# Cutting the one-hot look-ups of a graph kernel into parts, and its last sweep put on 128 partitions

## What was changed

In the paired sweeps a look-up is cut into its five chunks. Comparisons and matmuls of one chunk or two are put at each pair by two plans, `made` and `used`, up to `every` pairs ahead. The parts of a look-up stand between the turning of the next pair and the turning back of this one; at a looked-up pair they stand behind the turning back. All look-ups use a PSUM bank of their own (`ps[3]`).

The last sweep gets a function of its own, `sweep_max`: pairs on 128 partitions, every fourth looked up in parts in `ps[5]`, the second matrix of the layer as a 128 x 128 block diagonal `w3d`, the destination's rows turned by plain matmuls into either half of one bank, the relu in place in a ring of three. At the place where the two halves of the edges meet, a start value is made before the sweep, and the tail takes the maximum with the seam's row.

```diff
+            made = {3: {2: (0, 1), 0: (2, 3), 1: (4,)}, 4: {3: (0, 1), 0: (2,), 1: (3,), 2: (4,)}}.get(every)
+            used = {3: {2: (0,), 0: (1, 2), 1: (3, 4)}, 4: {3: (0,), 0: (1,), 1: (2,), 2: (3, 4)}}.get(every)
...
-                    def look_up(i, u):
+                    def look_up(i, u, c):
...
-                        bank = ps[3] if scale else ps[u % 2]
-                        for c in range(CHUNKS):
-                            wait_for(pe, onehot_up, group(onehot_up, i, u // every, c, CHUNKS))
-                            for k in range(CHUNK):
...
+                        gated(pe, onehot_up, group(onehot_up, i, u // every, c, CHUNKS))
+                        for k in range(CHUNK):
+                            for t in range(3):
+                                for h in range(2):
+                                    last = pe.matmul(ps[3][h * D:(h + 1) * D, :], pieces[:, c * CHUNK + k, t, :],
+                                                     onehot[:, c % OHR, k, h * BLK:(h + 1) * BLK],
...
                     def body(i, u, left):
                         if scale and is_look(u):
                             apply_kinds(i, u)
-                        if left:
+                        if left and not is_look(u + 1):
                             turn(i, u + 1)
+                        if not is_look(u):
+                            parts_at(used, i, u, left, look_up)
                         wait_for(pe, scanned, through(scanned, i, u + 1, per))
...
+                        if is_look(u):
+                            parts_at(used, i, u, left, look_up)
...
+        def sweep_max(table, idx_dram, look, every, pieces):
...
+            per, full = BODY, 16 * 2 * CPB
...
+            made = {2: (0, 1), 3: (2,), 0: (3,), 1: (4,)}
+            used = {2: (0,), 3: (1,), 0: (2,), 1: (3, 4)}
...
+                    def turn_spread(i, u):
...
+                        for c in range(CPB):
+                            for h in range(2):
+                                last = pe.matmul(ps[3][h * D:(h + 1) * D, c:BLK:CPB], EX2[:, u % 3, h, c * RW:c * RW + D],
+                                                 ident[:, :], start=True, stop=True)
...
+                    def body(i, u, left):
+                        wait_for(pe, relued, through(relued, i, u + 1))
+                        gated(pe, scanned, through(scanned, i, u))
+                        pe.matmul(ps[4][:, :], w3d[:, :], sums[:, u % 3, :], start=True, stop=True).then_inc(mixed, 1)
+                        if left > 1:
+                            turn_spread(i, u + 2)
+                            if not is_look(u + 2):
+                                turn(i, u + 2)
+                        if not first(i, u):
+                            turn_back(i, u - 1)
+                        parts_at(used, i, u, left, look_up)
...
+                    def body(i, u, left):
+                        parts_at(made, i, u, left, match)
+                        if not first(i, u):
+                            reduce_runs(i, u - 1)
+                        if left:
+                            spread_over(i, u + 1)
+                            join(i, u + 1)
...
-        sweep("max", tab_d, A["src_it"])
+        sweep_max(tab_d, A["src_pair"], rn, 4, spare_pieces)
```

More of the change, by code:

```diff
@@ L148, in build @@
         hold = sb("hold", [128, FLAGS, BLK], BF16)
-        cap = work[0:D, 1024:1024 + FLAGS * BLK // 2].bitcast(BF16).rearrange("p (s e) -> p s e", e=BLK)
         held = work[0:RW, 2560:2560 + 2 * BLK].rearrange("p (s e) -> p s e", e=BLK)
         prod = work[0:RW, 3584:3584 + 2 * BLK].rearrange("p (s e) -> p s e", e=BLK)
-        act_sb = work[0:D, 4608:4608 + 2 * BLK].rearrange("p (s e) -> p s e", e=BLK)
         run = sb("run", [128, 2, BLK])
@@ L160, in build @@
         wq = sb("wq", [D, D]); wk = sb("wk", [D, 3, D]); m2 = sb("m2", [D, RW])
-        w3 = sb("w3", [D, 2 * D]); w3t = sb("w3t", [D, 2, D]); w3b = sb("w3b", [D, D]); w3bt = sb("w3bt", [D, D])
+        w3 = sb("w3", [D, 2 * D]); w3t = sb("w3t", [D, 2, D]); w3b = sb("w3b", [D, D]); w3d = sb("w3d", [128, 128])
         emb = sb("emb", [4, D]); embT = sb("embT", [D, 4]); relT = sb("relT", [D, R8]); rid = sb("rid", [4, 1], I32)
@@ L664, in sweep @@
         def sweep(kind, table, idx_dram, scale=False, side={}):
-            spread = kind in ("score", "max")
+            spread = kind == "score"
             W = RW if kind == "score" else D
@@ L675, in sweep @@
             flags_read = held_up if kind == "score" else scanned
-            n_flags = 32 if kind == "max" else 16
             with nc.Block() as block:
@@ L690, in body @@
                         sp.dma_start(hold[0:W, u % FLAGS, :], seg_bcast(hold_d, b, W)).then_inc(flag_in[u % FLAGS], 16)
-                        if kind == "max":
-                            sp.dma_start(cap[:, u % FLAGS, :], seg_bcast(cap_d, b, D)).then_inc(flag_in[u % FLAGS], 16)
                         if spread:
@@ L760, in body @@
                                 turn_gathered(i, u + 1)
[L761 to L772, removed]
                         else:
@@ L776, in body @@
                             turn_back(i, u)
[L777 to L780, removed]
+                    if spread:
+                        turn_spread(0, 0)
+                    turn_gathered(0, 0)
                     all_blocks(pe, body, side.get("tensor"))
@@ L786, in spread_over @@
                         s = flag_in[u % FLAGS]
-                        wait_for(v, s, landed(s, i, u, FLAGS, n_flags))
+                        wait_for(v, s, landed(s, i, u, FLAGS, 16))
                         wait_for(v, heldt, through(heldt, i, u + 1))
@@ L810, in join @@
                         wait_for(v, held_up, through(held_up, i, u + 1))
-                        used = mixed if kind == "score" else relued
-                        wait_for(v, used, through(used, i, u - 1))
+                        wait_for(v, mixed, through(mixed, i, u - 1))
                         v.tensor_tensor(prod[0:W, u % 2, :], ps[u % 2][0:W, :], held[0:W, u % 2, :], op).then_inc(joined, 1)
                     def reduce_runs(i, u):
[L816 to L823, removed]
+                        wait_for(v, turned_, through(turned_, i, u + 1))
+                        s = flag_in[u % FLAGS]
+                        wait_for(v, s, landed(s, i, u, FLAGS))
+                        flag, val, ops = hold[0:D, u % FLAGS, :], ps[u % 2][0:D, :], (ALU.mult, ALU.add)
                         wait_for(v, scanned, through(scanned, i, u))
@@ L834, in body @@
                                 spread_over(i, u + 1)
-                        elif kind == "max":
-                            if not first(i, u):
-                                reduce_runs(i, u - 1)
-                            if left:
[L839 to L842, removed]
                         else:
@@ L850, in _ @@
                         spread_over(0, 0)
-                    if kind == "max":
-                        join(0, 0, ALU.add)
                     if scale:
@@ L858, in _ @@
                 def _(a):
[L859 to L862, removed]
                     def store_runs(i, u):
@@ L883, in body @@
                                         ).then_inc(stored[u % 4], 16)
[L884 to L890, removed]
                         else:
                             store_runs(i, u)
-                    if kind == "max":
-                        relu(0, 0)
                     all_blocks(a, body, side.get("scalar"))
             for s, on in ((turned_, True), (scaled, scale or kind == "score"), (scanned, kind != "score"),
-                          (heldt, spread), (held_up, spread), (joined, spread), (relued, kind == "max"),
+                          (heldt, spread), (held_up, spread), (joined, spread),
                           (mixed, spread), (backt, kind != "score"), (copied, True)):
@@ L903, in sweep @@
                 sent[s.num] += 16 * len(range(j, -(-NBP // GRP), 3))
-            for ring, by in ((flag_in, n_flags), (spread_in, 16 * spread), (gathered, 16 * CPB), (stored, 16),
+            for ring, by in ((flag_in, 16), (spread_in, 16 * spread), (gathered, 16 * CPB), (stored, 16),
                               (msg_out, 16 * (kind == "score"))):
@@ L953, in sweep_pairs, with parts_at @@
             n_look = per // every if every else 0
+            made = {3: {2: (0, 1), 0: (2, 3), 1: (4,)}, 4: {3: (0, 1), 0: (2,), 1: (3,), 2: (4,)}}.get(every)
+            used = {3: {2: (0,), 0: (1, 2), 1: (3, 4)}, 4: {3: (0,), 0: (1,), 1: (2,), 2: (3, 4)}}.get(every)
             def group(s, i, l, c, per_look):
                 return i * (n_look * per_look) + (sent[s.num] + l * per_look + c + 1)
+            def parts_at(plan, i, u, left, do):
+                away = every - 1 - u % every or every
+                if left >= away:
+                    j = u + away
+                    for c in plan[u % every]:
+                        do(i + j // per, j % per, c)
```

(66 more changed lines are left out.)

185 lines of the change are left out of this document (added).

## The program it belongs to

```python
def _gin_aggregate(x, src, dst):              # layer 0, twice
    return x + segment_sum(x[src], dst)
# layer 1, twice: msg = (x @ W[etype])[src] * norm[seg]; segment_sum(msg, dst)
# layer 2: attention scores of each edge, softmax within each run, weighted sum
# layer 3 (the last sweep):
    xi = x[dst]; xj = x[src]
    h = relu(concatenate([xi, xj - xi], -1) @ W1.T + b1)
    e = h @ W2.T + b2
    agg = segment_max(e, dst)
    return where(isneginf(agg), 0.0, agg)
```

## Baseline

| what | value |
|---|---|
| median of 3 runs | 6679.1 us (6677.42 to 6685.39) |
| the profiled execution's own time | 6676.5 us |
| its span | 6674.8 us |
| mean granted TensorE clock | 0.709 |
| TensorE, VectorE, GpSimd, ScalarE busy | 70%, 62%, 62%, 16% |
| gathers of the paired sweeps (L1010) | 2368, 970 ns each |
| gathers of the score and last sweeps (L716) | 1616, 955 ns each |
| comparisons (L1102) | 2700, 740 ns each |
| look-up matmuls (L1029) | 11250 + 4950 |

### Its profile

One profiled execution on the slowest core, in us unless ns is written; L12 is line 12 of the kernel. 1 busy time (PEld: TensorE's weight loads), 2 busy tenths in 40 slices (PEclk: granted clock), 3 DMA queues, 4 the chain that ended last, 5 costly groups with the idle time before them and its releaser, 6 DMA issues. The chain is left out here.

```text
span 6674.8 us, 93840 instructions
## 1 busy us (share of the span) xinstructions
PE 4703.3 (70%) x25732; PEld 2386.7 (36%) x25732; DVE 4144.2 (62%) x5449; ACT 1050.9 (16%) x2570; POOL 4156.6 (62%) x4319
## 2 busy tenths in 40 slices
PE   4686585777775767765767674667777364999996
PEld 2343242444443334333333342222222252333332
DVE  6888875677755666654666662444444686666665
ACT  0000001000012222222222221111111121222221
POOL 5566544777747756536756533777777136777776
PEclk9888786888867888886888885555555585555555
DMA  5454241444425444424544433545454393444443
GB/s 113 112 153 116 80 107 44 86 87 92 84 66 108 104 96 102 94 61 102 107 98 98 96 73 100 127 115 131 127 130 128 81 303 90 111 111 111 110 111 86
DMA packets 813392, 709.50 MB, mean 106 GB/s; under 512 B 327091, under 2 KB 708038, under 8 KB 809036
## 3 DMA queue, kind: packets, MB, share of 16 engines
q1 hardware_dynamic: 370760, 307.07, 17.7%
q0 software_dynamic: 163392, 179.39, 15.7%
q10 hardware_dynamic: 279092, 221.24, 10.2%
HBM read 458.15 MB, written 248.73 MB: 106 GB/s over the span
## 5 line engine op out<-in xcount | busy, mean ns | idle before, releaser
L1010 POOL DMA_INDIRECT G<-tab_d,idx x2368 | 2295.9, 970 | 1342.0 <-issue 767.7
L1102 DVE TENSOR_SCALAR work<-ps,node_no 125x1024 bf16<-125x1024 int16 x2700 | 1816.6, 740 | 791.1 <-PE ps L1029 788.6
L716 POOL DMA_INDIRECT G<-tab_d,idx x1616 | 1544.0, 955 | 520.3 <-issue 488.6
L1029 PE MATMUL ps<-work,PB 125*64 125x512 bf16 x11250 | 1328.0, 400 | 0.0
L1029 PEld LDWEIGHTS ps<-work,PB 125*64 125x64 bf16 x11250 | 649.9, 116 | 666.9 <-issue 142.8
L1163 ACT ACTIVATE O<-ps 128x512 f32<-128x512 f32 x404 | 241.3, 597 | 3020.8 <-PE ps L1065 2958.9
L813 DVE TENSOR_TENSOR work<-ps,work 76x512 f32<-76x512 f32 (+1 forms) x404 | 276.6, 685 | 624.0 <-PE ps L740 583.6
L1133 DVE TENSOR_TENSOR_SCAN run<-hold,run,ps 128x512 f32<-128x512 bf16 x404 | 513.6, 1271 | 234.0 <-PE ps L1039 198.7
L740 PE MATMUL ps<-ident,G 128*76 128x128 f32 (+1 forms) x1616 | 417.0, 413 | 330.8 <-DMA G<-tab_d,idx 256.2
L1065 PE MATMUL ps<-ident,run 128*128 128x128 f32 x1616 | 355.7, 357 | 406.6 <-DVE run L1133 397.5
L1029 PE MATMUL ps<-work,node_tiles 125*64 125x512 bf16 x4950 | 596.7, 407 | 0.0
(11 more groups left out here) (282 smaller groups left out, 3406.5 us busy)
## 6 DMA issues: line engine op xcount, KB each, us to landing
scan_d<-O ACTq DMA_DIRECT2D x505, 256.0 KB
G<-tab_d,idx POOLq DMA_INDIRECT x3984
work<-spread_d SPq DMA_DIRECT2D x404, 152.0 KB
hold<-hold_d SPq DMA_DIRECT2D x404, 128.0 KB
PC<-norm_d SPq DMA_DIRECT2D x68, 512.0 KB
spread_d<-PC ACTq DMA_DIRECT2D x28, 1152.0 KB
msg_d<-G ACTq DMA_DIRECT2D x202, 128.0 KB, 2.3
G<-msg_d SPq DMA_DIRECT2D x101, 256.0 KB, 7.6
```

The costliest lines, as they stand in the source:

```text
L716: g.indirect_dma_start(G[:, u, c, 0:width], None, table, bass.IndirectOffsetOnAxis(ap=idx[:, u // GRP, q:q + 1], axis=0)).then_inc(gathere ...
L1010: g.indirect_dma_start(GP[:, slot(u), c, h, :], None, table, bass.IndirectOffsetOnAxis(ap=idx[:, u // 2 % 3, q:q + 1], axis=0)).then_inc(g ...
L1029: last = pe.matmul(bank[h * D:(h + 1) * D, :], pieces[:, c * CHUNK + k, t, :], onehot[:, c % OHR, k, h * BLK:(h + 1) * BLK], start=c + k + ...
L1102: ins = v.tensor_scalar(onehot[:, c % OHR, k, :], src_ps.bitcast(I16), node_no[0:NP, n:n + 1], None, ALU.is_equal)
```

## Forecast, written ahead of the run

The bound differs by sweep: GpSimd in the second, serial look-up waits in the third and fourth, three close engines in the changed last sweep. 6679 - 260 - 50 - 125 + 15 = 6260 us, range 6110 to 6430.

## Measured

New time over old: 1.003, so close to no change.

The changed kernel takes 6701.2 us (6691.78 to 6703.57, seven runs) against 6679.1 us: a ratio of 1.003 with a 95% interval of 1.0018 to 1.0041. It is slower by 0.3%, where 6260 us was forecast, and lies outside the stated range of 6110 to 6430. The profiled execution has a span of 6701.2 us, against 6674.8, and its mean granted clock rose from 0.709 to 0.775.

A forecast was written before the change was run, and what follows sets the result against it.

The forecast's parts named there:

- the serial time: Third and fourth sweeps: waits around one-piece look-ups (17.49 us on TensorE), claimed to go once look-ups are cut into parts.
- 32 us for four pairs: Third and fourth sweeps: four pairs fall from 38 us to 32, about 130 us less in each sweep.
- VectorE's wait of 8.16 us: Third and fourth sweeps: VectorE's next comparison waits 8.16 us for the look-up, counted as serial time that parts remove.
- GpSimd's wait for indices: Third and fourth sweeps: GpSimd waits 7.94 us for indices behind unturned blocks, counted as serial time that parts remove.
- 50 us less were forecast for the first: First sweep: nearer to VectorE's limit than the third and fourth, so only 50 us taken as gain.
- next to nothing for the second: Second sweep: bound by GpSimd, 80 gathers in 100 us at 1.25 us each, so parts bring next to nothing.
- the 35 us for four pairs: Last sweep: with three engines close, four pairs take 35 us, about 885 us in place of 1010, 125 less.
- the 28 to 33 reckoned for any one engine: Last sweep, four pairs: GpSimd 30 us, VectorE 31, TensorE 28 to 33.
- a longer tail: Last sweep: the longer tail, with one more seam, takes back 15 us.
- The way to a slower kernel: Last sweep: clock stays at 0.50, four pairs take some 55 us, not 40; 380 us more, near 6740; slower: chance 0.07.

## Afterwards

### Why the prediction was wrong

**The main cause.** In the third and fourth sweeps the change lets VectorE make two chunks of comparisons for the next look-up, 6.7 us, ahead of sorting the present look-up by kind. Only the first can run beside the present look-up: the second waits for that look-up's end, since its last part reads the buffer. The second chunk delays the sorting by 3.4 us in each of 50 groups of four pairs, and while TensorE waits, 5.34 us instead of 2.05, its granted clock falls from 1.00 to 0.50, so that the products behind take 6.7 us instead of 3.7. With the sorting put between the two chunks, and nothing else changed, the kernel took 6391.2 us instead of 6701.2. With that order put into the kernel before, look-ups whole, it took 6943.5 us instead of 6677.3. So the cause is shown both by taking it out and by putting it in.

**The two halves of it.** With TensorE kept busy during the wait by 48 matmuls that nobody reads, and the late sorting left as it was, the kernel took 6555.9 us. So of the 310 us the clock makes 145, and the wait itself the other 165, which is what the timelines say: 5.34 - 2.05 = 3.3 us in each of 50 groups.

**The step that failed.** The forecast said that with look-ups in parts the serial time goes, since TensorE (70 of 100 us) and VectorE (63) leave room, and took 32 us for four pairs where there were 38, 130 us less in each of the two sweeps. That is an argument from shares. It did not follow what each engine does next in its own order around the looked-up pair, where look-up, sorting, products and scan hang on each other. Four pairs took 40 us (994.6 us / 25) and not 32; the two sweeps took 59.5 and 74.4 us more and not 130 less. In the stretch from 2600 to 2700 us TensorE was busy for 73 us in 100 and VectorE for 58: the room was there all along and was not used. The program alone would have told it: the plan puts chunks 0 and 1 at the looked-up pair, and the call stands above the sorting.

**A wait that was read as a cost.** The forecast named VectorE's wait of 8.16 us for the look-up as part of the serial time to be won. That wait is 7.82 us in the changed kernel and still 7.51 us in the version that is 310 us faster. There the chunk behind it ends 0.2 us after the look-up, whose end the sorting has to await in any case, so an earlier start would have brought next to nothing. GpSimd's wait for indices did move with the time of four pairs: 7.94 us before, 11.31 us after, and at most 4.9 us in 400 us of the faster version.

**What parts are worth when nothing else is in the way.** With the sorting in time the two sweeps took 848.9 and 847.0 us against 935: 86 and 88 us less each, two thirds of the 130 forecast. Four pairs then take 34 us, not 32. That kernel, at 6391.2 us, would have lain in the stated range. Its timeline shows one place where time is still lost, which the forecast did not name: once in four pairs TensorE waits about 3.6 us for ScalarE, which scales the gathered rows, and its clock falls again (0.86, then 0.50), so that the next 30 look-up matmuls take 5.1 to 5.4 us where others take 3.43. Three groups in a row look so, and the kernel before has such waits too (3.75 and 3.60 us in one group of its third sweep); no run tried to remove them.

```profile
2303.49 3.43 PE L991 MATMUL ps<-work,PB 125*64 125x512 bf16 x30
...
2311.20 1.08 PE L1013 MATMUL ps<-ident,GS 128*128 128x128 f32 x4 [3.60 <-ACT GS L1109]
...
2312.22 5.41 PE L991 MATMUL ps<-work,PB 125*64 125x512 bf16 x30
```

**The first two sweeps.** 50 us less were forecast for the first and next to nothing for the second; they gave 20.6 and 12.6. The direction was right and the first term too large. VectorE, named as the limit of the first sweep, was busy for 85 us in 100 there before (700 to 800 us) and 87 after, which fits; no run tested it.

**The last sweep.** The forecast had 1010 us before and 885 after; by the scans it took 1001.8 and then 877.7. The saving, 125 us, was right to 1 us, which is partly luck: both ends were 7 to 8 us too high, and the 35 us for four pairs were chosen above the 28 to 33 reckoned for any one engine. The reason held: four pairs took 35.1 us with TensorE busy for 86 us of 100 and VectorE for 82, and no engine full. A new wait shows on its timeline, TensorE idle for 4.81 us once in four pairs until the scan (L1340, at 6005.68) is done, which stands behind two chunks of comparisons; no run tried to remove it.

```profile
6005.68 1.27 DVE L1340 TENSOR_TENSOR_SCAN run<-PC,run,ps 128x512 f32<-128x512 bf16 x1
...
6007.10 2.05 PE L1270 MATMUL ps<-PC,w3d 128*128 128x512 f32 x2 [4.81 <-DVE run L1340]
...
6016.18 1.12 PE L1270 MATMUL ps<-PC,w3d 128*128 128x512 f32 x2
```

**The cost ahead of the last sweep.** The forecast had 15 us for a longer tail. The tail grew by 3.1 us, and the way from the fourth sweep to the last sweep's first scan by 30.4 us, which was not in the sum. Some 26 us of that lie between the last piece of the table's making and the first scan (34.1 us before, 60.3 after), so the last sweep with its start and its tail gained 91 us and not 124. The start of the kernel and the gaps between the other sweeps added 16 us more. The changed kernel's timeline ahead of the first scan shows four chunks of comparisons in a row (13.26 us), a fifth, and two subtractions of 1.8 us (one shown) that split the table:

```profile
5749.67 1.80 DVE L1298 TENSOR_TENSOR PA<-node_tiles,PB 125x1600 f32<-125x1600 f32 x1
...
5757.92 13.26 DVE L1316 TENSOR_SCALAR work<-ps,node_no 125x1024 bf16<-125x1024 int16 x20
...
5773.08 3.38 DVE L1316 TENSOR_SCALAR work<-ps,node_no 125x1024 bf16<-125x1024 int16 x5
5776.37 1.27 DVE L1340 TENSOR_TENSOR_SCAN run<-PC,run,ps 128x512 f32<-128x512 bf16 x1
```

**The clock, feared in the wrong place.** The way to a slower kernel was said to be a last sweep that stays at the slow clock. It runs at 0.93, and there its products took 1.12 us, for a pair, against 1.96 before, for a block (2.05 behind the wait above). The price of that rival does not add up either: 6679 - 260 - 50 + 380 + 15 is 6764 us, not 6740. The clock fell in the third and fourth sweeps, in the idle time behind each look-up, and the mean hid it: in the stretch from 2600 to 2700 us it was 0.85 before and 0.84 after. The Trainium skill, "TensorE: Matmul & The Clock Gate", section "HAM oscillation — how this bites in real kernels", describes this pattern, there with a wait for DMA: a wait between bursts throttles the clock and the next burst starts slow, every time round. The trace agrees: 0.76 and then 0.50 at the one set of products that was read in stretches of 2 us, and 1061 ns in the median of 400 of them against 592 before.

### What to carry to other kernels

When work is moved in an in-order engine's program, write down, for the one place where engines hang on each other, what stands ahead of the operation that others wait for; filler that doesn't fit beside the running work belongs behind it. Shares of busy time say that there is room, not that the order lets it be used, and a long wait on an engine with slack is not a gain to be had. Price an added wait of TensorE at its own length plus the slow clock, if that falls, for what follows: here 3.3 us of wait cost 6.2 us (310 us in 50 places).

### What the runs showed of the hardware

A wait of 2.05 us on TensorE behind a look-up left the clock at 1.00, and with one of 5.34 us it was lost (products of 592 and of 1061 ns in the median). It was also lost after the wait of 3.60 us for ScalarE. 48 matmuls whose result nobody reads kept it, and made the kernel 145 us faster. In the changed kernel it came back while TensorE ran nothing but the four float32 products (0.54 in 2618 to 2620, 1.00 in 2620 to 2622), so there it rose on plain float32 matmuls alone.

The last sweep of the kernel before held TensorE busy for 91.77 us in 100 at 0.50. Of its 5 us a block, 1.96 were float32 products and most of the rest float32 transposes; in the changed sweep the clock is 0.93. That sweep has bf16 look-ups among the float32 work, and it turns the destination's rows by plain matmuls and no longer by transposes; no run says which of the two raised the clock. The Trainium skill, "TensorE: Matmul & The Clock Gate", "Part 4: PE-mode transpose", says that the full clock does not engage for transposes. The trace fits that as far as such work did not raise the clock; transposes right behind a look-up still ran while it was at 1.00 (four in 0.75 us). No run here took transposes and products apart.
